# Two attention stages rewritten: scores in row halves, maxima six tiles ahead, one schedule for the preparation

**Trace summary.** The page is one execution under the profiler, slowest core; times in us unless marked ns, Lnnn a source line. Parts: engine busy times, 40 slices in busy tenths (PEclk is TensorE's granted clock), DMA queues, the critical chain, the costliest instruction groups (busy, mean ns, idle before and its releaser), DMA issues. The chain is left out here.

```text
span 1595.7 us, 20145 instructions
## 1 busy us (share of the span) xinstructions
PE 1338.8 (84%) x7033; PEld 973.8 (61%) x7033; DVE 950.1 (60%) x1900; ACT 629.0 (39%) x1064; POOL 257.7 (16%) x164
## 2 busy tenths in 40 slices
PE   5468788888794899659889898767999999999998
PEld 1335445454342789535455554436889899888897
DVE  3757567676554765556667676536655555555445
ACT  2225455554554332124545555535433222232221
POOL 4405317155010500410001001012000000000000
PEclk9759799899897899769989998987989999999999
DMA  7031130311302200121221302102001011010000
GB/s 245 6 67 23 24 68 1 68 23 23 68 1 72 59 1 1 45 63 27 46 46 24 68 16 52 23 26 79 16 26 34 1 43 33 12 34 1 16 16 30
DMA packets 36274, 60.97 MB, mean 38 GB/s; under 512 B 4611, under 2 KB 19060, under 8 KB 36190
## 3 DMA queue, kind: packets, MB, share of 16 engines
q1 hardware_dynamic: 36190, 59.87, 14.7%
HBM read 28.67 MB, written 2.41 MB: 19 GB/s over the span
## 5 line engine op out<-in xcount | busy, mean ns | idle before, releaser
L841 DVE TENSOR_REDUCE neg_max_a<-ps_max 128x1 f32<-128x512 f32 x512 | 324.8, 683 | 112.6 <-PE ps_max L488 111.7
L674 ACT ACTIVATE probs_a<-ps_ring 128x512 f32<-128x512 f32 x512 | 282.7, 595 | 235.8 <-PE ps_ring L498 230.1
L1628 PE MATMUL ps_h<-XS_m,W_m 128*128 128x512 f32 (+1 forms) x1260 | 320.7, 400 | 4.9 <-DVE W_m L1454 4.9
L1644 PE MATMUL ps_y<-W_m,HHI_m 128*128 128x288 f32 x1440 | 295.8, 299 | 7.3 <-DVE HLO_m L1532 6.2
L498 PE MATMUL ps_ring<-STK 96*128 96x512 f32 x512 | 247.2, 486 | 54.2 <-DMA STK<-neg_max_rows_a 35.6
L1382 ACT ACTIVATE G_m<-ps_h,b1T 128x512 f32<-128x512 f32 x180 | 123.4, 688 | 406.6 <-PE ps_h L1628 404.7
L1628 PEld LDWEIGHTS ps_h<-XS_m,W_m 128*128 128x128 f32 (+1 forms) x1260 | 233.2, 192 | 48.4 <-issue 5.3
L1644 PEld LDWEIGHTS ps_y<-W_m,HHI_m 128*128 128x128 f32 x1440 | 239.4, 191 | 26.3 <-DVE HLO_m L1532 8.7
L488 PE MATMUL ps_max<-STK 96*128 96x512 f32 x512 | 230.6, 459 | 0.8
L498 PEld LDWEIGHTS ps_ring<-STK 96*128 96x128 f32 x512 | 106.0, 208 | 201.2 <-ACT probs_a L674 126.9
L1644 PE MATMUL ps_y<-W_m,HLO_m 128*128 128x288 f32 x720 | 213.6, 297 | 0.0
(11 more groups left out here) (172 smaller groups left out, 1119.9 us busy)
## 6 DMA issues: line engine op xcount, KB each, us to landing
STK<-src_a SPq DMA_DIRECT2D x192, 144.0 KB
raw_m<-in_L_cond_w SPq DMA_DIRECT2D x18, 576.0 KB, 4.0
X<-in_x SPq DMA_DIRECT2D x1, 2304.0 KB, 15.9
gates<-mod_rows SPq DMA_DIRECT2D x4, 576.0 KB, 5.1
out<-X SPq DMA_DIRECT2D x4, 576.0 KB, 3.0
raw_m<-in_L_cond_w SPq DMA_DIRECT2D x14, 144.0 KB, 2.6
wm_s<-in_L_cond_w_mod SPq DMA_DIRECT2D x1, 1728.0 KB
wm_s<-in_L_cond_w_adaln SPq DMA_DIRECT2D x1, 1728.0 KB
```

Of the source, the lines that this page charges most:

```text
L674: act.activation(probs[:, i % 2, j, :], ps_ring[:, n % RING, :], ACT.Exp, scale=SCALE).then_inc(ring_done, 1)
L841: dve.reduce_max(neg_max[:, (n % HG) * TB + n // HG:(n % HG) * TB + n // HG + 1], ps_max[:, n % MAX_RING, :], AX, negate=True).then_inc(ma ...
L1628: mm = pe.matmul(ps_h[:, c % 3, :], W1[e % n_slots][0:r, w, P * c:P * c + P], XS[0:r, x, bass.ds(b * NB, NB)], start=(m == 0), stop=(m == ...
L1644: mm = pe.matmul(ps_y[:, k, 0:C], h[:, c % 3, cols], w2[:, w, c, :], start=(c == 0 and m == 0), stop=(c == NHC - 1 and m == 2))
```

**Old kernel.**

- median of 3 runs: 1596.82 us (1596.64 to 1597.25)
- profiled execution: 1597.53 us, span 1595.7 us
- busy: PE, PE weight loads: 1338.8 us (84%), 973.8 us (61%)
- busy: DVE, ACT, POOL: 950.1 us (60%), 629.0 us (39%), 257.7 us (16%)
- mean granted clock of TensorE: 0.905 of full speed
- first and last exponential of attention 0: near 109 us and 485 us
- first and last exponential of attention 1: near 711 us and 1068 us

**Task.**

```
xn = _ln(x) * (1 + sc_msa) + sh_msa
qkv = xn @ w_qkv + b_qkv               # 288 -> 864
q, k, v = split into 16 heads of 18
q = _ln(q, g_q); k = _ln(k, g_k)       # block 0 only
attn = softmax(q @ k.T * 18 ** -0.5)
o = (attn @ v) @ w_proj + b_proj
x = x + g_msa * o
# then an MLP (block 0), a mixture of four experts (block 1)
```

**Patch.**

- The two stacks of a head pair go to rows 0 to 54 and 64 to 118 of a 128-row `STK`; a group's four heads are two halves of two. Score matmuls read one half, and the program alternates between the halves.
- The maxima run six tiles ahead of the exponentials, over batch boundaries, and `neg_max`, `neg_max_rows` and `src` are doubled. The maximum rows no longer share the ring of the exponentials.
- A `Plan` places every other piece of work at (tile, slot) for all batches; the loop is unrolled. The values of a tile are two parts of 256 columns each. `XO`, `y` and two or three `V` are buffers of their own.
- Block 0: the mean over a head is taken out of `w_qkv` and its bias once in setup; both gains are multiplied into q as it leaves PSUM. Block 1: q and k come out of the projection transposed.
- ScalarE modulates and GpSimd splits `XS`; a group is loaded with twelve DMAs where it was six.

```diff
-KS_ROWS = 96
+HALVES, PER_HALF = 2, 2
+class Plan:
+    STEPS = B * NG * TB
+    AHEAD = 6
+    HEADS_EXP, HEADS_MAX = (0, 2, 1, 3), (2, 0, 3, 1)
+    def __init__(self, head_norm):
+        batch = {"oA": (20, 0), "oB": (20, 2), "oC": (21, 0) if head_norm else (20, 3)}
+        group = {"m": (-2, 1), "o": (7, 0), "OT": (5, 0)}
...
+            for n, r in enumerate((-24, -23, -21, -20, -19, -17, -16, -15)):
+                batch[f"qkv{n // 2}{'ab'[n % 2]}"] = (r, 2)
...
+            group |= {"q": (-10, 0), "k": (-10, 2)}
...
+    def centre(self, dve, S):
...
+        for n, (part, rows) in enumerate(parts):
+            dve.tensor_tensor(heads(part), heads(part), self.means[0:rows, n, :].unsqueeze(2)
+                              .to_broadcast([rows, 2 * NH, HD]), ALU.subtract).then_inc(self.centred, 1)
...
-                pe.matmul(ps_max[:, (i * HG + j) % MAX_RING, :], STK[g][:, 0, j, P * i:P * i + P],
-                          STK[g][:, 1, j, :], start=True, stop=True).then_inc(max_full, 1)
+                half, jj = divmod(plan.HEADS_MAX[at], PER_HALF)
+                rows = slice(64 * half, 64 * half + M_ROW)
...
+                pe.matmul(ps_max[:, n % MAX_RING, :], STK[g][rows, 0, jj, P * i:P * i + P],
+                          STK[g][rows, 1, jj, :], start=True, stop=True).then_inc(max_full, 1)
...
+                half, jj = divmod(plan.HEADS_EXP[at], PER_HALF)
+                rows = slice(64 * half, 64 * half + M_ROW + 1)
...
+                pe.matmul(ps_ring[:, n % RING, :], STK[g][rows, 1, jj, P * i:P * i + P],
+                          STK[g][rows, 0, jj, :], start=True, stop=True).then_inc(ring_full, 1)
...
+                cols = slice(NB // 2 * part, NB // 2 * part + NB // 2)
...
+            for t_ in range(-AHEAD, plan.last + 1):
+                for at in range(HG):
+                    if at % 2 == 0 and 0 <= t_ < STEPS:
+                        exp_scores(t_, at)
+                    if t_ + AHEAD < STEPS:
+                        max_scores(t_ + AHEAD, at)
+                    if at % 2 == 1 and 0 <= t_ < STEPS:
+                        exp_scores(t_, at)
+                    if 1 <= t_ <= STEPS and at in VALUES_AT[(t_ - 1) % TB]:
+                        values(t_ - 1, VALUES_AT[(t_ - 1) % TB].index(at))
+                    for b, use in plan.at(t_, at):
...
+                            others(b, use)
...
+                        for half in range(HALVES):
+                            row = 64 * half + HD * at
+                            sp.dma_start(f(STK[g][row:row + HD, s_, :, :]),
+                                         f(src[G % 2][36 * half:36 * half + 36, part, :])
+                                         ).then_inc(loaded[g], 16)
```

More of the change, by code:

```diff
@@ L48, in rows_of @@
     return 96 if plane == 4 else P
[L51 to L81, removed]
@@ L124, in __init__ @@
                     self.loads.append((rest[CR * r:CR * r + CR, :], L[name][2 * P:C, :]))
+        self.by_heads = l > 0
         self.biases = [(S["bqkv"][:, :], L["b_qkv"].partition_broadcast(P)),
                        (S["bproj"][:, :], L["b_proj"].partition_broadcast(P))]
-        if l == 0:
-            self.biases += [(S["gain"][:, i, :], g.partition_broadcast(P))
-                            for i, g in enumerate((L["g_q"], L["g_k"]))]
+        for half in range(HALVES):
+            rows = slice(HD * PER_HALF * half, HD * PER_HALF * (half + 1))
+            if l == 0:
+                for i, g in enumerate((L["g_q"], L["g_k"])):
+                    self.biases.append((S["gain"][rows, i:i + 1],
+                                        g.unsqueeze(1).to_broadcast([HD, PER_HALF])))
+            else:
+                heads = L["b_qkv"][0:QKW].rearrange("(x h j d) -> h d j x", h=HALVES, j=PER_HALF, d=HD)
+                for j in range(PER_HALF):
+                    self.biases.append((S["bqkT"][rows.start + j:rows.stop:PER_HALF, :], heads[half][:, j, :]))
         self.weights_in = sem(f"weights_in{l}")
@@ L142, in split @@
         for n, (dst, raw, rest) in enumerate(self.tiles):
-            split_weights(eng, copy, self.split_step, 3 * n, dst, raw[:, :, :], rest[:, :])
+            split_weights(eng, copy, self.split_step, 3 * n, dst, raw[:, :, :], rest[:, :],
+                          self.by_heads and n == 0)
+    def centre(self, dve, S):
+        heads = lambda ap: ap.rearrange("p (h d) -> p h d", d=HD)
+        _, raw, rest = self.tiles[0]
+        parts = [(raw[:, 0, 0:QKW], P), (raw[:, 1, 0:QKW], P), (S["bqkv"][:, 0:QKW], P),
+                 (rest[:, 0:QKW], 3 * CR)]
+        dve.wait_ge(self.weights_in, 16 * len(self.loads))
+        self.wait_biases(dve)
+        dve.tensor_tensor(S["gain"][:, 2:3], S["gain"][:, 0:1], S["gain"][:, 1:2], ALU.mult)
+        for n, (part, rows) in enumerate(parts):
+            dve.reduce_sum(self.means[0:rows, n, :], heads(part), AX).then_inc(self.centred, 1)
+        dve.wait_ge(self.centred, 4)
+        dve.tensor_scalar(self.means[:, 0:3, :], self.means[:, 0:3, :], 1.0 / HD, None, ALU.mult
+                          ).then_inc(self.centred, 1)
+        dve.tensor_scalar(self.means[0:3 * CR, 3, :], self.means[0:3 * CR, 3, :], 1.0 / HD, None, ALU.mult
+                          ).then_inc(self.centred, 1)
+        dve.wait_ge(self.centred, 6)
+        for n, (part, rows) in enumerate(parts):
+            dve.tensor_tensor(heads(part), heads(part), self.means[0:rows, n, :].unsqueeze(2)
+                              .to_broadcast([rows, 2 * NH, HD]), ALU.subtract).then_inc(self.centred, 1)
+        dve.wait_ge(self.centred, 10)
     def wait_biases(self, queue):
@@ L425, in _, with fill, transposes @@
         def _(pe):
-            def fill(use, where):
-                k, n = ORDER.at(use, where)
-                if not isinstance(n, int) or n > 1:
+            def fill(b, use):
+                k, n = plan.turns[b, use]
+                if n > 1:
                     pe.wait_ge(free[k], n - 1)
                 return ps_shared[:, k, :], full[k]
-            def transposes(use, where, rows, tile):
-                ps, filled = fill(use, where)
+            def transposes(b, use, rows, tile):
+                ps, filled = fill(b, use)
                 for i in range(TB):
@@ L451, in qk_transposes @@
[L451 to L460, removed]
-                if i == 0:
[L462 to L479, removed]
-                    for n, (w, x) in enumerate(PAIRS):
-                        r = rows_of(w)
-                        mm = pe.matmul(ps[:, 0:C], XS[0:r, x, P * i:P * i + P], Wproj[0:r, w, :],
-                                       start=(n == 0), stop=(n == len(PAIRS) - 1))
-                    mm.then_inc(filled, 1)
@@ new lines, in o_transposes, with out_transposes, xs_wait @@
+            def o_transposes(b, use):
+                c, rows = x_rows(use)
+                for g in range(NG):
+                    wait_free(pe, b, f"o{g}")
+                transposes(b, use, rows, lambda i: ON[:, i, P * c:P * c + rows])
+            def out_transposes(b, use):
+                pe.wait_ge(ot_done, b * NG + int(use[1]) + 1)
+                transposes(b, use, P, lambda i: OT[:, P * i:P * i + P])
+            def xs_wait(b):
+                if b == 0:
+                    pe.wait_ge(xs_hi, 4)
+                    pe.wait_ge(xs_lo, 2)
+                    pe.wait_ge(xs_lo_rest, 1)
+                else:
+                    pe.wait_ge(xs_ready, 3 * b)
@@ new lines, in products, with qkv @@
+            def products(ps, filled, lhsT, rhs, pairs):
+                for n, (w, x) in enumerate(pairs):
+                    mm = pe.matmul(ps, lhsT(w, x, rows_of(w)), rhs(w, x, rows_of(w)),
+                                   start=(n == 0), stop=(n == len(pairs) - 1))
+                mm.then_inc(filled, 1)
+            def qkv(b, use):
+                i, h = int(use[3]), "ab".index(use[4])
+                xs_wait(b)
+                ps, filled = fill(b, use)
+                products(ps[:, 0:HALF], filled,
+                         lambda w, x, r: XS[b % N_XS][0:r, x, P * i:P * i + P],
+                         lambda w, x, r: Wqkv[0:r, w, HALF * h:HALF * h + HALF], PAIRS)
@@ L585, in _, with others @@
-            max_rows(1, None)
-            batch("first", 0)
-            with pe.Fori(1, B - 1) as b:
-                batch("loop", b)
-            batch("last", B - 1)
-            k, n = ORDER.at(f"o{NG - 1}", ("last", B - 1))
-            pe.wait_ge(free[k], n)
-            o_transposes(after)
-            project(after, range(TB))
+            def others(b, use):
+                if use[0] == "x":
+                    x_transposes(b, use)
+                elif use[0:3] == "qkv":
+                    qkv(b, use)
+                elif use[0] == "V":
+                    values_in(b, use)
+                elif use[0] in "qk":
+                    qk_in(b, use)
+                elif use[0] == "m":
+                    max_rows(b, use)
+                elif use in ("oA", "oB", "oC"):
```

(207 more changed lines are left out.)

877 lines of the change are left out of this document (381 added, 496 removed).

**Forecast.** TensorE was taken as the fullest engine in both attention stages (311.9 of 376 and 306.7 of 357 us). 1597 less 122 for overlapping halves and 55 for recovered idle time gave 1420 us, range 1370 to 1500.

**Effect.** Faster: a run takes 7.9% less time than it did.

| | before | after |
|---|---|---|
| median | 1596.73 us (1590.59 to 1597.25) | 1468.40 us (1461.66 to 1476.17) |
| ratio | | 0.9206, 95% interval 0.9153 to 0.9259 |
| profiled execution, span | 1597.53, 1595.7 us | 1476.17, 1474.4 us |

A forecast was written before the change was run, and what follows sets the result against it.

The forecast's parts named there:

- The first term: Score matmuls in both attention stages: neighbours in different 64-row halves overlap, saving 61 us per layer, 122 us in all.
- the second: Group boundaries in both attention stages: spread preparation, values in two parts and maxima six tiles ahead recover about 55 us.
- If the two halves overlap, eight score matmuls cost four slots, 4 x 0.24 x 64 = 61 us less per layer: Attention stages: a tile's eight score matmuls, now 0.24 us apart, take four slots if halves overlap; 122 us in all.
- the case for which the prediction had about 1540 us: Score matmuls: if the two halves do not overlap, 122 us stay and the time is about 1540 us.
- The average tile: Attention 0: four maxima (2.73 us) or four exponentials (2.38 us) per query tile do not hold the average 5.9 us.
- About half of the idle 64 and 50 us, say 55 us: TensorE's idle time around serial blocks at group boundaries in the two attention stages: the new schedule should recover about half.
- The centring of weights and eight more maxima roughly cancel: Before the first exponential: weight centring and eight maxima of 683 ns offset head centring and gain leaving VectorE and GpSimd.
- VectorE does not bind first: Attention stages: each would take near 285 us, above VectorE's present busy time of 243.5 and 221.0 us.
- the SP queue may come close: DMA queue for stack loads: five loads hold it 4.1 us, and there will be twelve per group.
- The strongest way to the other side: Twelve loads and two maximum rows per group, issued late by one queue, stall groups; halves gain nothing: 1640 us; slower 0.04.

**Why the prediction was right in direction and wrong in its reason.**

The forecast was 1420 us (1370 to 1500) from 1597; the kernel takes 1468 us. The change moved 128 us where 177 were forecast: 122 from two score matmuls sharing the array, 55 from less waiting. The first term came to nothing and the second to more than twice its size, so that the total fell inside the range is luck.

**The main cause.** The gain comes from TensorE no longer waiting at the boundaries of the groups, and from the clock that the waits had lowered. In the two attention stages TensorE was idle for 109 us and is now idle for 21, and it ran at half clock for 125 us and now does for 70; the stages are 141 us shorter in the profiled executions, and the start takes 17 us of that back. The largest part of the waiting was for the maxima of the next group: of 79 us idle between the groups in the old kernel, 52 were for the last reduction and for the DMA of the maximum rows, 18 for the single `src` buffer. With the lead put back from six tiles to four, and the maximum rows taken at the boundary, the new kernel takes 1659.8 us, 191 us more and above the 1596.7 us of the old one; TensorE is idle for 110 us again, and at half clock for 334. So the lead is needed for the gain. How much of the 128 us is its own stays open, since that variant leaves its waits unfilled where the old kernel did other work in them, and the doubled `src` was not put back alone. The preparation in larger pieces costs 36 us (1504.5 us).

**"If the two halves overlap, eight score matmuls cost four slots, 4 x 0.24 x 64 = 61 us less per layer": wrong, and this is the step that failed.** The overlap is real: in the new trace the two matmuls of a pair start within 0.01 us of each other. But with every score matmul on all 128 rows, where no two can overlap, the new schedule takes 1466.6 us, the same as with the halves (1468.4). That is the case for which the prediction had about 1540 us. The halves in the old schedule give 1607.6 us, 0.6% more than without. Three things were left out of the sum.

- A pair has neighbours. It was priced at 0.24 us saved wherever it stands. At full clock it saves 0.21 us where nothing stands between two pairs, 0.13 us beside values, and loses 0.02 to 0.10 us beside blocks on the full array: four transposes of an output are followed by the next score after 0.59 us with halves and 0.35 us with full rows (medians). Attention 1, at clocks of 0.98 and 1.00, is 12 us shorter with the halves, not 61.
- The clock. In attention 0 it was 0.90 with the halves and 1.00 with full rows, and the stage is 14 us longer with the halves. The estimate for 61 us at half clock is a cost of 26 us.
- The average tile. The prediction set ScalarE's 2.38 us per tile against an average of 5.9 us. Where pairs stand close together, one exponential holds ScalarE for 0.60 us while a pair takes 0.34, so TensorE waits: in the old schedule, where such pairs now start 0.34 us apart in place of 0.57, the halves raised its idle time from 109 to 132 us.

With both matmuls of a slot in the same half the kernel takes 1546.0 us: the overlap inside the slots is worth 78 us and the half shape costs 79 us, both with what they do to the clock. The Trainium skill (TensorEngine Tiling (Array Packing), Key Properties) says that changing the tiling mode, and not just the tile, drains the TensorE. The traces agree in part: the block of transposes takes 0.2 us more before the next half-row score, but a values part takes 0.56 us before a score of either shape, and no run separates a drain from other causes.

**"About half of the idle 64 and 50 us, say 55 us": right mechanism, too small.** TensorE's idle time inside the two stages fell by 88 us (109 to 21). Half was an assumption, and the time that the waits cost through the clock was put at nothing: with full rows the new schedule is 143 us shorter in the two stages, 100 us of it idle time; the rest goes with a clock that stays at 1.00 where it was 0.90 and 0.93.

**"The centring of weights and eight more maxima roughly cancel": wrong by 17 us.** The first exponential starts at 126.3 us, before at 109.3. The first maximum's matmul starts 6 us earlier than before (89.6 us, before 95.4), but from there to the first exponential it takes 36.7 us in place of 13.9: the old kernel ran 16 maxima in a row, the new one sets them among the second batch's preparation. The two tiles more of lead are 3 us of it, since with four tiles of lead the first exponential starts at 123.7 us.

**"VectorE does not bind first" and "the SP queue may come close": both held inside the stages.** VectorE is busy 204 of 299 and 194 of 281 us, TensorE 280 and 277. A load holds the queue 0.8 us there, and twelve fit in a group's 17 to 19 us.

**The strongest way to the other side,** late loads stalling each group by over 6 us for 1640 us, did not come. (Its sum doesn't close: 32 groups at 6 us on top of 1540 would be over 1730 us.) A neighbour of it did in the variant with four tiles of lead, by the maximum rows and not the stacks.

**What to carry to other kernels.**

Where a loop has a chain over several engines and a DMA at each boundary, look for enough lead to take the chain out, and count the lower clock behind each wait beside the idle time: the idle time went down by 88 us here, the two stages by 141. The time from the last useful matmul to the next across a boundary shows where to look, but not the gain, because it holds other work that has to go somewhere (215 us here, of which 79 were idle).

Two matmuls that overlap by array tiling are worth most where many of them follow each other and the engine that takes their results keeps up. Count what stands on either side, and compare the clock of a whole stage, before counting the saving. A block that is longer in total but split evenly can be no worse than the shorter one when it feeds a ring two deep.

**What the runs showed of the hardware.**

- Two score matmuls of 55 and 54 rows in different 64-row halves start together. From such a pair to the next pair takes a median of 0.34 us, to another shape 0.43 us; a single 128-row matmul of the same 512 columns is followed after 0.23 us by a full-row block and after 0.33 us by values in 32-column groups. Four full-array transposes are followed by a half-row score after 0.59 us and by a full-row score after 0.35 us.
- Waits of 2.9 us bring the clock down. In the variant with four tiles of lead the exponentials' matmuls waited 32 times for the maximum rows, 2.9 us each. In four cases the clock was at half (1.2 GHz) already; in each of the other 28 it fell from full to half within 2 us before or after TensorE resumed, as behind 314.32 us. The Trainium skill (TensorE: Matmul & The Clock Gate, HAM oscillation) describes a clock that falls again at each DMA wait of a loop; this trace agrees.
- The halves go with a lower clock even where TensorE is hardly idle. The same schedule had a mean granted clock of 0.940 to 0.946 in its four runs with full-row scores and 0.913 to 0.925 with halves; the old schedule 0.900 to 0.911 and 0.861 to 0.874. Which property of the half-row matmuls does it was not tried; the full-row scores and those of the old schedule's variant also hold other numbers than the real ones.
